# Slices: 64x64 blocks, joined weights and a new order of the steps

## What was changed

The query and value weights are multiplied into the token weights once (wfqv), so that queries and values are formed from the slice means instead of from the slice tokens. The gather, the scores, the turning of the probabilities and the attention output use 64x64 blocks on all four quarters of the array, or full transposes. Values go to PSUM banks Z, and the other results of the slice attention trade banks TB and UB. The products of weights move into turn 0. The bias addition on GpSimd waits for the first logits. Every step has a new phase, with a period of 100 per turn.

```diff
-    wqk = wb("wqk", [P, P])
+    wqk = wb("wqk", [P, D])
     wvo = wb("wvo", [P, HP * D])
     L2 = range(2)
+    wfxT = sb("wfxT", [P, HP, D])
+    wfqv = sb("wfqv", [P, 2, HP, 2, D])
...
     def add_bias(pool):
         pool.wait_ge(s.loaded, 16 * s.n_loaded)
+        pool.wait_ge(s.logits, 1)
         h3 = H[:].rearrange("p (n d) -> p n d", d=D)
         nc.gpsimd.tensor_tensor(h3, h3, bout[:].unsqueeze(1).broadcast_to([P, NP * NC, D]), ALU.add).then_inc(s.biased, 1)
...
-        pe.wait_ge(s.loaded, 16 * s.n_loaded)
-        for j in range(2):
-            pe.matmul(ps[D * j:D * (j + 1), 1, 0:D], wq[:], wk[:], start=True, stop=True)
-            for hp in range(HP):
-                c = D * (2 * hp + j)
-                mm = pe.matmul(ps[D * j:D * (j + 1), 2, D * hp:D * (hp + 1)], wv[:], wout[:, c:c + D], start=True, stop=True)
-        mm.then_inc(s.wab, 1)
...
+    def products(pe, t):
+        if t == 0:
+            for j, r in enumerate(HALVES):
+                pe.matmul(ps[r, TB, 0:D], wq[:], wk[:], start=True, stop=True)
+                for hp in range(HP):
+                    c = D * (2 * hp + j)
+                    mm = pe.matmul(ps[r, TB, D * (hp + 1):D * (hp + 2)], wv[:], wout[:, c:c + D], start=True, stop=True)
+            mm.then_inc(s.wab, 1)
+    def keep_products(dve, t):
+        if t == 0:
+            nc.vector.tensor_tensor(wfx[:], wfx[:], wfx0[:], ALU.subtract).then_inc(s.wabc, 1)
+            dve.wait_ge(s.wab, 1)
+            nc.vector.tensor_copy(wqk[:], ps[:, TB, 0:D]).then_inc(s.wabc, 1)
+            nc.vector.tensor_copy(wvo[:], ps[:, TB, D:D * (HP + 1)]).then_inc(s.wabc, 1)
+    def turn_wfx(pe, t):
+        if t == 0:
+            pe.wait_ge(s.wabc, 1)
+            for hp in range(HP):
+                mm = pe.transpose(ps[:, TB + 1, D * hp:D * (hp + 1)], wfx[0:D, P * hp:P * (hp + 1)], ident[0:D, 0:D])
+            mm.then_inc(s.wfxt, 1)
+    def copy_wfx(act, t):
+        if t == 0:
+            act.wait_ge(s.wfxt, 1)
+            nc.scalar.activation(wfxT[:].rearrange("p h d -> p (h d)"), ps[:, TB + 1, 0:HP * D], ACT.Copy).then_inc(s.wfxtc, 1)
+    def join_weights(pe, t):
+        if t == 0:
+            pe.wait_ge(s.wabc, 3)
+            pe.wait_ge(s.wfxtc, 1)
+            for i in range(2):
+                for hp in range(HP):
+                    c = D * hp
+                    for j, r in enumerate(HALVES):
+                        for k in HALVES:
+                            mm = pe.matmul(ps[k, TB + j, HP * D * i + c:HP * D * i + c + D], wfxT[r, hp, :], wvo[r, c:c + D] if i else wqk[r],
+                                           start=True, stop=True)
+            mm.then_inc(s.wfqv, 1)
+    def keep_joined(act, t):
+        if t == 0:
+            act.wait_ge(s.wfqv, 1)
+            for i in range(2):
+                src = ps[:, TB:TB + 2, HP * D * i:HP * D * (i + 1)].rearrange("p j (h d) -> p h j d", d=D)
+                nc.scalar.activation(wfqv[:, i], src, ACT.Copy).then_inc(s.wfqvc, 1)
...
-            pe.wait_ge(s.zt, t)
+            pe.wait_ge(s.voc, t)
         for k in range(2):
             for hp in range(HP):
+                q = D * (HP * k + hp)
                 for b, r in enumerate(HALVES):
-                    q = D * (HP * k + hp)
-                    mm = pe.matmul(ps[:, Z + b, q:q + D], w[c][r, k, P * hp:P * (hp + 1)], xn[t % 2][r, c, k, :],
-                                   start=(c == 0 and k == 0 and hp == 0), stop=(c == NC - 1), skip_group_check=True)
+                    for j, h in enumerate(HALVES):
+                        n = P * hp + G * j
+                        mm = pe.matmul(ps[h, Z + b, q:q + D], w[c][r, k, n:n + G], xn[t % 2][r, c, k, :],
+                                       start=(c == 0 and k == 0 and hp == 0), stop=(c == NC - 1), skip_group_check=True)
         mm.then_inc(s.z, 1)
...
-                mm = pe.transpose(ps[:, TB + k, P * hp:P * (hp + 1)], w[c][:, k, P * hp:P * (hp + 1)], ident[:])
+                mm = pe.transpose(ps[:, UB + k, P * hp:P * (hp + 1)], w[c][:, k, P * hp:P * (hp + 1)], ident[:])
         mm.then_inc(s.turnedw, 1)
...
     def slice_tokens(pe, t):
         pe.wait_ge(s.zt, t + 1)
+        pe.wait_ge(s.wt, NC * (t + 1))
+        for hp in range(HP):
+            for j, h in enumerate(HALVES):
+                for k, r in enumerate(HALVES):
+                    c = D * (2 * hp + j)
+                    mm = pe.matmul(ps[h, UB + k, P * hp:P * (hp + 1)], wfx[r, c:c + D], zt[r, :, hp, G * j:G * (j + 1)], start=True, stop=True)
+        mm.then_inc(s.st, 1)
+    def slice_queries(pe, t):
+        pe.wait_ge(s.zt, t + 1)
         if t:
             pe.wait_ge(s.free, t)
+        else:
+            pe.wait_ge(s.wfqvc, 2)
+        for hp in range(HP):
+            for j, h in enumerate(HALVES):
+                for k, r in enumerate(HALVES):
+                    mm = pe.matmul(ps[h, TB + k, P * hp:P * (hp + 1)], wfqv[r, 0, hp, j], zt[r, :, hp, G * j:G * (j + 1)], start=True, stop=True)
+        mm.then_inc(s.q, 1)
+    def slice_values(pe, t):
+        pe.wait_ge(s.zt, t + 1)
         for hp in range(HP):
             for j in range(2):
+                c = D * (2 * hp + j)
                 for k, r in enumerate(HALVES):
-                    c = D * (2 * hp + j)
-                    mm = pe.matmul(ps[D * j:D * (j + 1), UB + k, P * hp:P * (hp + 1)], wfx[r, c:c + D],
-                                   zt[r, :, hp, G * j:G * (j + 1)], start=True, stop=True)
-        mm.then_inc(s.st, 1)
+                    for b, h in enumerate(HALVES):
+                        mm = pe.matmul(ps[h, Z + k, c:c + D], zt[r, b, hp, G * j:G * (j + 1)], wfqv[r, 1, hp, j], start=True, stop=True)
+        mm.then_inc(s.vo, 1)
...
-    def slice_qv(pe, t):
-        pe.wait_ge(s.stc, t + 1)
-        pe.wait_ge(s.wt, NC * (t + 1))
-        for k in range(2):
-            mm = pe.matmul(ps[:, TB + k, :], wqk[:], st[:, k].rearrange("p h b g -> p (h b g)"), start=True, stop=True)
-        mm.then_inc(s.q, 1)
-        for k in range(2):
-            for hp in range(HP):
-                for b in range(2):
-                    c = D * (2 * hp + b)
-                    for r in HALVES:
-                        mm = pe.matmul(ps[r, UB + k, c:c + D], st[r, k, hp, b, :], wvo[r, D * hp:D * (hp + 1)], start=True, stop=True)
-        mm.then_inc(s.vo, 1)
...
     def slice_scores(pe, t):
+        pe.wait_ge(s.stc, t + 1)
         pe.wait_ge(s.qc, t + 1)
-        for k in range(2):
-            for hp in range(HP):
-                for b in range(2):
-                    c = D * (2 * hp + b)
-                    for r in HALVES:
-                        mm = pe.matmul(ps[r, TB + k, c:c + D], qt[r, k, hp, b, :], st[r, k, hp, b, :], start=True, stop=True)
+        for hp in range(HP):
+            for b in range(2):
+                c = D * (2 * hp + b)
+                for k in range(2):
+                    for j, r in enumerate(HALVES):
+                        mm = pe.matmul(ps[HALVES[j ^ k], UB + j, c:c + D], qt[r, k, hp, b, :], st[r, k, hp, b, :], start=True, stop=True)
         mm.then_inc(s.s, 1)
...
     def turn_probs(pe, t):
         pe.wait_ge(s.probs, t + 1)
+        pe.wait_ge(s.qc, t + 1)
+        for j in range(2):
+            for hp in range(HP):
+                mm = pe.transpose(ps[:, TB + j, P * hp:P * (hp + 1)], pr[:, j, hp].rearrange("p b g -> p (b g)"), ident[:])
+        mm.then_inc(s.turnedp, 1)
+    def copy_pt(act, t):
+        act.wait_ge(s.turnedp, t + 1)
+        nc.scalar.activation(flat(pt[:]), banks(TB), ACT.Copy).then_inc(s.pt, 1)
+    def slice_out(pe, t):
+        pe.wait_ge(s.pt, t + 1)
         pe.wait_ge(s.voc, t + 1)
         for k in range(2):
             for hp in range(HP):
-                for b in range(2):
-                    c = D * (2 * hp + b)
-                    for r in HALVES:
-                        mm = pe.matmul(ps[r, UB + k, c:c + D], pr[r, k, hp, b, :], ident[r, r], start=True, stop=True)
-        mm.then_inc(s.turnedp, 1)
-    def copy_pt(act, t):
-        act.wait_ge(s.turnedp, t + 1)
-        nc.scalar.activation(flat(pt[:]), banks(UB), ACT.Copy).then_inc(s.pt, 1)
-    def slice_out(pe, t):
-        pe.wait_ge(s.pt, t + 1)
-        for k in range(2):
-            for hp in range(HP):
-                for b in range(2):
-                    c = D * (2 * hp + b)
-                    n = 8 * k + 2 * hp + b
-                    for r in HALVES:
-                        pe.matmul(ps[r, TB + k, c:c + D], pt[r, k, hp, b, :], vo[r, k, hp, b, :], start=True, stop=True)
-                    for r in HALVES:
-                        mm = pe.matmul(ps[r, UB, 2 * ROW + n:2 * ROW + n + 1], pt[r, k, hp, b, :], one[r], start=True, stop=True)
+                n = HP * k + hp
+                for b, r in enumerate(HALVES):
+                    for j, h in enumerate(HALVES):
+                        pe.matmul(ps[h, UB + b, D * n:D * (n + 1)], pt[r, j, hp, j ^ k, :], vo[r, k, hp, j, :], start=True, stop=True)
```

(74 more changed lines are left out.)

## What the kernel has to compute

```python
def _L0_ffn_ref(x, W_fx, b_fx, W_x, b_x, W_slice, b_slice, W_q, W_k, W_v, W_out, b_out, temperature):
    H = 8; D = 64; G = 64          # heads, channels of one, slices of one
    fx_mid = (x @ W_fx + b_fx).reshape(B, N, H, D).transpose(0, 2, 1, 3)
    x_mid = (x @ W_x + b_x).reshape(B, N, H, D).transpose(0, 2, 1, 3)
    temp = jnp.clip(temperature, 0.1, 5.0)
    slice_weights = jax.nn.softmax((x_mid @ W_slice + b_slice) / temp, axis=-1)
    slice_norm = slice_weights.sum(axis=2)
    slice_token = jnp.einsum('bhnc,bhng->bhgc', fx_mid, slice_weights)
    slice_token = slice_token / (slice_norm[..., None] + 1e-05)
    q, k, v = slice_token @ W_q, slice_token @ W_k, slice_token @ W_v
    attn = jax.nn.softmax(jnp.einsum('bhgc,bhkc->bhgk', q, k) * D ** -0.5, axis=-1)
    out_slice = jnp.einsum('bhgk,bhkc->bhgc', attn, v)
    out_x = jnp.einsum('bhgc,bhng->bhnc', out_slice, slice_weights)
    return out_x.transpose(0, 2, 1, 3).reshape(B, N, H * D) @ W_out + b_out

h = _L0_tok_ref(x, ...)                                # Fourier operator on 32 images of 64x64
h = jnp.concatenate([h, txt], axis=1)                  # 32 rows of 192 tokens of 64 channels
h = h + _L0_attn_ref(_layernorm(h, axis=-1), ...)      # attention
h = h + _L0_ffn_ref(_layernorm(h, axis=-1), ...)       # slices: the part that the change acts on
h = h + _L1_attn_ref(_layernorm(h, axis=-1), ...)      # recurrence
h = h + _L1_ffn_ref(_layernorm(h, axis=-1), ...)       # experts
```

## The kernel as it stood

| | before |
|---|---|
| median of 3 runs | 2537.6 us (2532.32 to 2547.28) |
| the profiled execution: its time, and its span | 2550.06 us, 2547.9 us |
| mean granted TensorE clock of that execution | 0.855 |
| share of the span: TensorE, VectorE, ScalarE, GpSimd | 79%, 60%, 41%, 5% |
| 1420 to 1460 us: TensorE busy, VectorE busy, clock | 35.38 us, 17.87 us, 0.70 |
| 1500 to 1540 us: the same | 32.25 us, 26.12 us, 0.96 |
| 1540 to 1580 us: the same | 33.34 us, 25.64 us, 0.96 |
| 1580 to 1620 us: the same | 34.91 us, 19.40 us, 0.74 |
| 1660 to 1700 us: the same | 33.24 us, 23.08 us, 0.96 |

### Its profile

The page is one execution under the profiler, slowest core; times in us unless marked ns, Lnnn a source line. Parts: engine busy times, 40 slices in busy tenths (PEclk is TensorE's granted clock), DMA queues, the critical chain, the costliest instruction groups (busy, mean ns, idle before and its releaser), DMA issues. The chain is left out here.

```text
span 2547.9 us, 66235 instructions
## 1 busy us (share of the span) xinstructions
PE 2019.4 (79%) x29627; PEld 1576.4 (62%) x29627; DVE 1528.1 (60%) x3317; ACT 1038.4 (41%) x1814; POOL 117.9 (5%) x82
## 2 busy tenths in 40 slices
PE   5699778987789877994886888876777777767997
PEld 3566666666566665652774777765666666655775
DVE  7566656666666666564546456545666666664544
ACT  5646656567555676442331233232222222212332
POOL 4000000000000000001001000000000000011000
PEclk8899888998889888896987789897878878875998
DMA  2100001000010000003000000000000000000001
GB/s 79 42 2 3 3 2 39 1 4 3 2 39 1 4 3 2 1 1 81 1 1 1 2 2 2 2 2 1 2 1 2 2 2 2 2 2 1 1 1 25
DMA packets 20625, 23.34 MB, mean 9 GB/s; under 512 B 16773, under 2 KB 18822, under 8 KB 19653
## 3 DMA queue, kind: packets, MB, share of 16 engines
q1 hardware_dynamic: 20344, 19.12, 2.7%
HBM read 17.01 MB, written 2.10 MB: 8 GB/s over the span
## 5 line engine op out<-in xcount | busy, mean ns | idle before, releaser
L573 ACT ACTIVATE fno_V<-ps,fno_wb_col 128x512 f32<-128x512 f32 x256 | 164.3, 687 | 210.6 <-DVE fno_XS L521 210.6
L521 DVE BATCH_NORM_STATS2 fno_XS<-ps 128x6 f32<-128x512 f32 x256 | 165.8, 690 | 131.8 <-PE ps L474 131.8
L322 DVE COPY fno_stage<-ps 128x512 f32<-128x512 f32 x200 | 137.7, 691 | 135.3 <-PE ps L229 130.5
L290 ACT ACTIVATE fno_XS<-ps 32x288 f32<-32x288 f32 x256 | 171.7, 671 | 46.0 <-PE ps L257 37.5
L287 DVE COPY fno_XS<-ps 32x288 f32<-32x288 f32 x256 | 171.9, 672 | 28.0 <-PE ps L257 17.9
L474 PEld LDWEIGHTS ps<-fno_iy,fno_XS 48*128 48x128 f32 x2048 | 124.2, 187 | 103.9 <-issue 103.9
L296 ACT ACTIVATE fno_V<-fno_V,fno_agg 128x512 f32<-128x512 f32 x192 | 148.3, 807 | 4.1 <-DVE fno_agg L557 2.6
L474 PE MATMUL ps<-fno_iy,fno_XS 48*128 48x128 f32 x2048 | 148.7, 285 | 0.0
L471 PE MATMUL ps<-fno_V,fno_conv 64*64 64x512 f32 x1024 | 139.7, 615 | 0.7
L229 PE MATMUL ps<-fno_ident,fno_V 128*128 128x128 f32 x768 | 135.4, 306 | 0.0
L250 PE MATMUL ps<-fno_ident,fno_stage 128*128 128x128 f32 x300 | 67.1, 366 | 79.8 <-DVE fno_XS L287 66.1
(11 more groups left out here) (372 smaller groups left out, 4265.6 us busy)
## 6 DMA issues: line engine op xcount, KB each, us to landing
fno_W<-in_modes SPq DMA_DIRECT2D x4, 2304.0 KB, 8.6
out<-H SPq DMA_DIRECT2D x6, 256.0 KB, 4.7
H<-in_txt SPq DMA_DIRECT2D x4, 256.0 KB, 5.2
fno_V<-in_grid SPq DMA_DIRECT2D x2, 336.0 KB
fno_XS<-in_x SPq DMA_DIRECT2D x1, 512.0 KB
fno_V<-in_lifts SPq DMA_DIRECT2D x1, 512.0 KB
image_tokens<-fno_XS SPq DMA_DIRECT2D x16, 32.0 KB
H<-image_tokens SPq DMA_DIRECT2D x2, 256.0 KB, 3.9
```

The source lines that it names most:

```text
L290: return nc.scalar.activation(dst, src, ACT.Copy)
L322: nc.vector.tensor_copy(VB[t % 3].rearrange("p t n -> p (t n)"), ps[:, t % 3, :]).then_inc(s_vb, 1)
L521: nc.vector.bn_stats(stats[:, unit(p, s, e), :], ps[:, 4 + 2 * (s % 2) + e, :]).then_inc(s_st, 1)
L573: act.activation(V[:, 2 * p + e, 512 * s:512 * (s + 1)], ps[:, 4 + 2 * (s % 2) + e, :], ACT.Identity, bias=wb_col[:]).then_inc(s_vw, 1)
```

## Measured

Change in run time: -3.8%.

| | before | after |
|---|---|---|
| median | 2539.87 us (4 runs) | 2441.22 us (4 runs, 2436.25 to 2444.6) |
| ratio, with its 95% interval | | 0.9616 (0.9584 to 0.9648) |
| span of the profiled execution | 2547.9 us | 2442.8 us |
| slices stage, last write of H by attention to last write of H by slices | 1366.4 to 1727.2: 360.8 us | 1361.1 to 1625.1: 264.0 us |
| the same, up to the first of the eight | 88.3 us | 69.7 us |

The account below looks back on a forecast made before the run. TensorE's work plus its queue waits bound the stage: -5 us a turn, -40 in eight, less some 5 for lowered clock, about 5 freed at the start, together -40 us. Predicted 2498 us, 2468 to 2526 at 8 in 10.

Parts of the forecast that it names:

- The stage is bound by TensorE's work plus the waits of its in-order queue: Slices stage: TensorE busy 32 to 33 us of 40, about 7 us a turn waits; no other engine comes near.
- The gather, twice the matmuls of half the size, should again cost about 2 us a chunk: Gather: 64 matmuls on four quarters should cost about 2 us, as 32 took 2.00 us before; no gain.
- About 2 us of work a turn go, with the queries and the turning of the probabilities: TensorE work per turn: queries from the means, 1.10 us instead of 1.98; turning gains 1 us at full clock; about -2 us.
- About 3 us of waits a turn go, 1 behind the copy of the slice tokens and 2 by the new interleaving: TensorE waits per turn: -1 us behind the slice-token copy, -2 us as half of the remaining idle.
- Some 5 us are lost to turns at a lowered clock: Eight turns of the stage: some 5 us of the 40 us gain are lost to turns at a lowered clock.
- Holding the bias addition back frees about 5 us at the start: Start of the stage: holding GpSimd's addition until the first logits frees about 5 us, of which a little returns later.
- The other side: Gather: if 64x64 matmuls cost as much as 64x128, each chunk costs 2 us more, 48 us in all, ending near 2546.
- the forecast's 5 us a turn: Stage, per turn: about -2 us of work, -1 us of wait and -2 us of idle; -40 us in eight turns.

## Afterwards

### Why the time fell 2.5 times as far as forecast

The main cause of the measured outcome is the form of the small matmuls: blocks of 64x64 on all four quarters of TensorE, which work at the same time, in the gather, the values, the scores and the attention output. With the gather back in its old 64x128 blocks and the other three on the two diagonal quarters, all else as changed, the kernel took 2511.2 us instead of 2441.2: 70 us of the 98.65. Under the old order of the steps the same blocks were worth 81.9 us (2544.4 to 2462.5). Much of this acts through the clock: with two idle products in the wait before the probabilities are turned, which held the granted clock at 1.00, the new order without these blocks took 2462.5 us, so 48.7 of its 70 us came back. With the same idle products in the changed kernel (2442.8 us) the blocks are still worth 19.7 us; its clock there was 0.94 over the middle turns, so this is not their price at a fully held clock. With only the order of the steps put back the kernel took 2462.5 us, 21.3 us more than changed.

Point by point:

- *The stage is bound by TensorE's work plus the waits of its in-order queue.* Right for before: 32.6 us busy and 6.3 idle in a turn of 38.9. After, VectorE's 22.7 us is as long as TensorE's 22.2, in a turn of 27.8.
- *The gather, twice the matmuls of half the size, should again cost about 2 us a chunk.* This step failed. 64 records of 64x64 on four quarters took 1.14 us (values), 1.16 (scores), and 1.16 in a gather chunk at full clock (the kernel with the old order shows one undisturbed), against 1.90 to 2.08 for these steps before. The forecast had read 1.10 us for 32 records of 128 columns as a pace of records, about 34 ns each. On four quarters the time went with the columns instead: half the columns a record took half the time, about 18 ns a record. The Trainium skill, "TensorEngine Tiling (Array Packing)", section "Tiling Modes", states that different tiles work independently and load weights and multiply in parallel. The trace agrees: from two diagonal quarters to four, 64 records went from 2.08 us to 1.14. For the gather, whose old blocks of 64 rows by 128 columns already covered the array in two halves, no run isolates why 32 of them took 1.90 us.
- *About 2 us of work a turn go, with the queries and the turning of the probabilities.* Right for these two, and short by what it left out: values, scores and attention output were not in the sum at all, and the gather stood in it at no gain. With the idle products holding the clock at 1.00, the new order with the old blocks kept TensorE busy 26.9 us a turn against 29.2 in the kernel before, the idle products not counted (144.59 us in five turns, less 1.98 a turn; 192.41 in six, less 2.84): 2.3 us. With these blocks, and the clock as it came, its busy time fell by 10.4 us a turn.
- *About 3 us of waits a turn go, 1 behind the copy of the slice tokens and 2 by the new interleaving.* The 2 is called half of the idle time that remained, which by the forecast's own 7 us less 1 would be 3. In the same two kernels at the held clock the time not filled by useful work fell from 6.4 us to 3.6, so close to 3 us came. In the changed kernel it fell only from 6.3 to 5.5: the wait behind that copy did shrink, from 1.14 us to 0.20, but new gaps came, 1.38 us in the turn shown.
- *Some 5 us are lost to turns at a lowered clock.* The second failed step, with the wrong sign. The kernel before was itself losing 25.8 us: with three idle products in the 3.7 us before the turning of the probabilities, and nothing else changed, it took 2511.7 us. In turns of 37.2 us the first gather chunk behind that wait took 2.4 to 2.6 us and the next its usual 2.00; in the turns of 44.6 and 45.0 both chunks and the output between them ran at the lower clock (3.68 us a chunk). The change raised the granted clock of six turns from 0.88 to 0.92 instead of lowering it. The Trainium skill, "TensorE: Matmul & The Clock Gate", Part 1, states that the throttled state is the default and that activity releases it. The runs agree: in the kernel before and in the changed one without these blocks, activity without use for the result held the granted clock at 1.00. The changed kernel gained nothing from it (2442.8 us); there the clock still fell behind the new gaps, and what that still costs is not measured.
- *Holding the bias addition back frees about 5 us at the start.* Right: from the last write of attention to the first normalised tokens it took 15.3 us before and 9.8 after, and the VectorE steps beside the addition kept their 1.22 us.
- *The other side, 64x64 matmuls at the price of 64x128 ones, ends near 2546 us.* It did not come.

So the forecast's 5 us a turn for the parts that it priced came out (35.7 us a turn to 30.4 at the held clock); it missed by the price of the 64x64 blocks on four quarters and by the clock. With the idle products in every kernel the gain splits in three steps, about 95 of the 98.65 us: 26 for the clock in the kernel before (2537.5 to 2511.7), 49 for the new order, joined weights, transposes and start together (to 2462.5), 20 for the four quarters (to 2442.8). Without idle products the parts do not add up: the old blocks and the old order cost 70.0 and 21.3 us alone and 103.2 together. With both put back nothing was left (2544.4 us, ratio 1.0011): the 10.5 us that the transposes saved in six turns were matched by 10.6 us more of gather, at a granted clock of 0.80 against 0.88.

Open is why the clock falls in some turns and not in others: without these blocks the wait ahead was 2.60 us in turns of either kind. Open too is why shorter blocks cost less clock: the transposes behind the wait ran slowly in five of eight turns of the changed kernel and in four of eight without its blocks, yet the clock of the middle turns was 0.92 and 0.83. The shares of joined weights, transposes and start were not run apart, and gather, values, scores and output were put back only together.

### What to carry to other kernels

Price a small matmul by the columns that it streams and by how many quarters of the array work at once, not by the number of instructions: 64 records of 64 columns took 2.08 us on two diagonal quarters and 1.14 on four. This has a floor: in the attention output eight records of one column still took 0.09 us where eight of 64 columns took 0.14, from the start of one group to the next (L1334 and L1331):

```profile
1501.57 0.23 PE L1334 MATMUL ps<-sl_one,sl_pt 64*64 64x1 f32 x8
1501.66 0.31 PE L1331 MATMUL ps<-sl_vo,sl_pt 64*64 64x64 f32 x8
1501.80 0.23 PE L1334 MATMUL ps<-sl_one,sl_pt 64*64 64x1 f32 x8
```

Before a sum of work is trusted, compare the same group of instructions in several turns. Where one form shows two durations a factor of 1.8 apart, the clock is a term of its own, and a few idle products in the wait ahead of it tell its size (26 us here), if the granted clock then shows that they held it. A saving measured beside such a wait can come out at several times its price (70 us instead of 20 for the four quarters) or at nothing (the shorter transposes beside the old blocks and the old order).

### What the runs showed of the hardware that was not expected

- Fast small matmuls ran into gaps that no semaphore explains, of 0.2 to 1.9 us, mostly in the midst of a gather, of the scores or of the attention output: 13.4 us in the changed kernel's stage, 15.9 with idle products, 4.2 under the old order, and none in the five kernels that have the gather, values, scores and output in their old blocks. The traces hold a hint that the instructions themselves came late. All 38 of these gaps end 1.2 to 1.6 us after a 16 KB packet of the instruction queue has ended (one packet ended at 1505.69 us, the gap of 1.38 us at 1507.07), where about 6% of all moments of the stage lie so behind a packet. No run changed the number or the supply of instructions, so this cause is not shown.
- Beside GpSimd's bias addition of 5.62 us a VectorE subtraction with operands in SBUF took 6.14 us instead of 0.67, while a reduction and a subtraction that read PSUM took their usual 1.22 us beside it.
- Two to three us of useless products per turn made a kernel faster by 26 us (the kernel before), and by 49 us (two quarters under the new order).
